# A table of vertical pixel pairs written twice in place of four times, and gathers of 128 rows in place of 112

### What is the reference?

```python
def corner(yi, xi, wgt):
    valid = (yi >= 0) & (yi < Hh) & (xi >= 0) & (xi < Ww)
    yc = jnp.clip(yi, 0, Hh - 1).astype(jnp.int32)
    xc = jnp.clip(xi, 0, Ww - 1).astype(jnp.int32)
    v = jax.vmap(lambda xb, yb, xb2: xb[:, yb, xb2])(x, yc, xc)
    return v * (wgt * valid.astype(x.dtype))[:, None]
...
sampled = _deform_sample(x, ys, xs) * msk[:, None]      # sum of four corners, 9 taps
out = jnp.einsum('bckhw,ock->bohw', sampled, weight.reshape(O, C, K))
...
x = x + _L0_conv_ref(_gn(x), ...)    # deformable layer
x = x + _L1_conv_ref(_gn(x), ...)    # Haar details, 1x1 convolution, batch norm, relu
```

### What was edited?

The entry of a pixel now holds that pixel and its lower neighbour only, 2 x 256 float32. Each piece is stored twice. A gather still copies 4096 bytes for each partition, beginning at the entry of its index, and so reads that entry and the next one; the four corners come in another order (upper left, lower left, upper right, lower right), and the weights are written in that order. The index buffers and the destination of the gathers have 128 partitions in place of 112; the indices of partitions 112 to 127 are set once, to one entry of the table, and nothing reads what they fetch.

```diff
--- before.py
+++ after.py
@@ -54,8 +54,8 @@
 TS = W + 2
 TR = NP * ROWS + 1
 TE = TR * TS
-WRITTEN = NP * 64
-ZEROS = 6
+WRITTEN = NP * 32
+ZEROS = 4
 GATHERS = K * NT
 SLOTS = 9
 SBUFS = 9
@@ -88,7 +88,7 @@
 
 def build(nc, x, xp, pw, pwb, dw, dwb, wdef, bias, wl1, gamma, beta, ident_in, sel_in, gavg_in, grid_in, out):
 
-    tables = [nc.dram_tensor(f"table{i}", (TE, 4, C), F32, kind="Internal").ap() for i in range(2)]
+    tables = [nc.dram_tensor(f"table{i}", (TE, 2, C), F32, kind="Internal").ap() for i in range(2)]
     x1_d = nc.dram_tensor("x1_d", (B, C, HW), F32, kind="Internal").ap()
     y_d = nc.dram_tensor("y_d", (B, C, HW), F32, kind="Internal").ap()
     x1_v = x1_d.rearrange("b (m p) n -> b p m n", p=P)
@@ -141,8 +141,8 @@
         idx_ring = sb("idx_ring", [TP, RING, GATHERS], U32)
         wt_ring = sb("wt_ring", [TP, RING, 4, GATHERS])
 
-        idx_a = sb("idx_a", [TP, NT, K], U32)
-        idx_b = sb("idx_b", [TP, NT, K], U32)
+        idx_a = sb("idx_a", [P, NT, K], U32)
+        idx_b = sb("idx_b", [P, NT, K], U32)
         wts = sb("wts", [TP, 3, NT, K])
         wts0 = sb("wts0", [TP, NT, K])
         slots_all = sb("slots", [P, SLOTS, 4, C])
@@ -201,6 +201,7 @@
         front_dve = sem("front_dve")
         idx_ready = sem("idx_ready")
         idx_staged = sem("idx_staged")
+        idx_padded = sem("idx_padded")
         slot_claimed = sem("slot_claimed")
 
         sp_passed, dve_passed, pe_passed = sem("sp_passed"), sem("dve_passed"), sem("pe_passed")
@@ -334,14 +335,10 @@
             for table in tables:
                 rows = table.rearrange("(r e) s c -> r e s c", e=TS)
                 for dy in range(2):
-                    for dx in range(2):
-                        span = rows[1 - dy:TR - dy, :, 2 * dy + dx, :]
-                        span = span[:, TS - 2:TS, :] if dx else span[:, 0:TS:TS - 1, :]
-                        sp.dma_start(span, zeros[0:TR - 1, :].rearrange("p (a c) -> p a c", a=1)
-                                     .broadcast_to((TR - 1, 2, C))).then_inc(zeroed, 16)
-                    sp.dma_start(rows[dy * (TR - 1), :, 2 * dy:2 * dy + 2, :],
-                                 zeros[0:TS, :].rearrange("p (a c) -> p a c", a=1).broadcast_to((TS, 2, C)))\
-                        .then_inc(zeroed, 16)
+                    span = rows[1 - dy:TR - dy, 0:TS:TS - 1, dy, :]
+                    sp.dma_start(span, zeros[0:TR - 1, :].rearrange("p (a c) -> p a c", a=1)
+                                 .broadcast_to((TR - 1, 2, C))).then_inc(zeroed, 16)
+                    sp.dma_start(rows[dy * (TR - 1), :, dy, :], zeros[0:TS, :]).then_inc(zeroed, 16)
 
             def load_piece(n):
 
@@ -359,15 +356,14 @@
 
                     sp.wait_ge(combined, (fb - 1) * (NG * GATHERS) + SLOTS)
                 for dy in range(2):
-                    for dx in range(2):
-                        rows = tables[fp].rearrange("(r e) s c -> r e s c", e=TS)
-                        span = rows[bass.ds(piece * ROWS + (1 - dy), ROWS), 1 - dx:1 - dx + W, 2 * dy + dx, :]
-                        sp.dma_start(span.rearrange("r e c -> e r c"), rows_t[:])\
-                            .then_inc(table_written[fp], 16)
+                    rows = tables[fp].rearrange("(r e) s c -> r e s c", e=TS)
+                    span = rows[bass.ds(piece * ROWS + (1 - dy), ROWS), 1:1 + W, dy, :]
+                    sp.dma_start(span.rearrange("r e c -> e r c"), rows_t[:])\
+                        .then_inc(table_written[fp], 16)
 
             def rows_stored(fb, piece, fp):
 
-                sp.wait_ge(table_written[fp], fb // 2 * WRITTEN + (piece * 64 + 64))
+                sp.wait_ge(table_written[fp], fb // 2 * WRITTEN + (piece * 32 + 32))
                 sp.sem_inc(rows_free, 1)
 
             def norm_image(b, fp):
@@ -481,7 +477,7 @@
                 def stage_indices(buf, n_staged):
 
 
-                    nc.gpsimd.tensor_copy(buf[:].rearrange("p t k -> p (t k)"),
+                    nc.gpsimd.tensor_copy(buf[0:TP].rearrange("p t k -> p (t k)"),
                                           idx_ring[:, bass.ds(ring, 1), :].rearrange("p a n -> p (a n)"))\
                         .then_inc(idx_staged, 1)
                     pool.wait_ge(idx_staged, g * 2 + n_staged)
@@ -497,7 +493,7 @@
                     pool.wait_ge(combined, after_combined(g, n - SLOTS))
                     pool.sem_inc(slot_claimed, 1)
                     pool.indirect_dma_start(
-                        slots[:, n % SLOTS, :, :].rearrange("p s c -> p (s c)"), None,
+                        slots_all[:, n % SLOTS, :, :].rearrange("p s c -> p (s c)"), None,
                         tables[bp].rearrange("e s c -> e (s c)"),
                         bass.IndirectOffsetOnAxis(ap=buf[:, t, k:k + 1], axis=0),
                     ).then_inc(gathered[n % SLOTS], 16)
@@ -506,6 +502,9 @@
                 pass
 
 
+            for buf in (idx_a, idx_b):
+                nc.gpsimd.memset(buf[:].rearrange("p t k -> p (t k)"), (ABOVE + 1) * TS + 1).then_inc(idx_padded, 1)
+            pool.wait_ge(idx_padded, 2)
             pool.wait_ge(setup_dve, SETUP_DVE)
             pool.wait_ge(zeroed, 2 * ZEROS * 16)
             schedule(pool, norm_image, second_image, step)
@@ -697,7 +696,7 @@
                 after(11)
                 for cy in range(2):
                     for cx in range(2):
-                        dst = wt_ring[:, bass.ds(ring, 1), 2 * cy + cx, :].rearrange("p a (t k) -> p (a t) k", t=NT)
+                        dst = wt_ring[:, bass.ds(ring, 1), 2 * cx + cy, :].rearrange("p a (t k) -> p (a t) k", t=NT)
                         last = nc.vector.tensor_tensor(dst, my[:, cy], (frac if cx else frac0)[:, :, K:2 * K],
                                                        ALU.mult)
                 last.then_inc(idx_ready, 1)
```

### Where does the old version spend its time?

How to read it: one execution, slowest core, us unless ns; L and a number is a source line. 1 busy time by engine, 2 the same in 40 slices (tenths; PEclk the granted TensorE clock), 3 DMA queues, 4 the chain that set the end, 5 groups by cost and what they waited for, 6 DMA issues and landing times.

```text
span 4762.7 us, 75600 instructions
## 1 busy us (share of the span) xinstructions
PE 3896.4 (82%) x16808; PEld 2632.7 (55%) x16808; DVE 3269.4 (69%) x8391; ACT 2116.5 (44%) x4523; POOL 2400.3 (50%) x2132
## 2 busy tenths in 40 slices
PE   4879898989898987888888898998889888777720
PEld 3746565656565665655565565665666555434410
DVE  3257787867776876677677777776777777777642
ACT  2344555444444454444454454544454544444322
POOL 0045555656555655565646555465656565555300
PEclk9889999989898998999999998998999898888865
DMA  5399999999999998999999998999999999999779
GB/s 150 93 260 293 304 313 279 296 269 264 261 283 257 288 271 244 274 262 265 259 263 290 258 290 255 296 263 269 259 268 288 273 264 260 252 263 273 215 268 360
DMA packets 452606, 1263.68 MB, mean 265 GB/s; under 512 B 44184, under 2 KB 190440, under 8 KB 452184
## 3 DMA queue, kind: packets, MB, share of 16 engines
q0 software_dynamic: 258048, 924.97, 71.6%
q1 hardware_dynamic: 194264, 335.91, 22.2%
HBM read 1064.67 MB, written 196.03 MB: 265 GB/s over the span
## 4 chain that ended last, share of the span: by engine, by line
DMA 37%; PE 24%; issue 19%; DVE 12%; ACT 4%; POOL 2%; SPq 1%; DVEq 1%; POOLq 0%; ACTq 0%
DMA slots<-table,idx_a 15%; DMA slots<-table,idx_b 13%; PE bank L1223 9%; PE bank L1151 9%; DVE comb L716 8%; DMA table<-rows_t 5%; POOL slots L499 2%; PE bank L1209 2%; DMA result<-x1img 2%; PE bank L1128 2%; ACT comb L930 1%; DMA result<-w_def 1%; PE bank L1275 1%; DVE ybuf L819 1%; PE bank L1186 1%
## 5 line engine op out<-in xcount | busy, mean ns | idle before, releaser
L716 DVE SCALAR_TENSOR_TENSOR comb<-slots,wts,comb 112x256 f32<-112x256 f32 x6048 | 2472.9, 479 | 934.6 <-ACT comb L930 799.7
L499 POOL DMA_INDIRECT slots<-table,idx_a x1120 | 1206.7, 1077 | 1389.1 <-DVE comb L716 907.9
L1223 PE MATMUL bank<-samp,w_def 128*128 128x448 f32 x4032 | 1775.7, 588 | 62.1 <-ACT samp L989 62.0
L930 ACT ACTIVATE comb<-slots,wts 112x256 f32<-112x256 f32 x2016 | 988.1, 509 | 1744.2 <-DMA slots<-table,idx_b 996.1
L499 POOL DMA_INDIRECT slots<-table,idx_b x896 | 1159.8, 1294 | 586.6 <-DVE comb L716 374.4
L1223 PEld LDWEIGHTS bank<-samp,w_def 128*128 128x128 f32 x4032 | 806.0, 210 | 753.0 <-issue 661.3
L1209 PE MATMUL bank<-ident,comb 112*128 112x112 f32 x4032 | 611.3, 286 | 429.5 <-ACT samp L989 275.8
L1209 PEld LDWEIGHTS bank<-ident,comb 112*128 112x128 f32 x4032 | 473.0, 151 | 623.5 <-issue 352.8
L1151 PE MATMUL bank<-win_h,w_zh 128*128 128x480 f32 x1568 | 664.4, 424 | 2.4 <-DVE win_l L643 2.4
L1151 PE MATMUL bank<-win_h,w_zl 128*128 128x480 f32 x1568 | 599.4, 382 | 0.0
L1151 PE MATMUL bank<-win_l,w_zh 128*128 128x480 f32 x1568 | 597.2, 381 | 0.0
(11 more groups left out here) (101 smaller groups left out, 1716.8 us busy)
## 6 DMA issues: line engine op xcount, KB each, us to landing
table<-rows_t SPq DMA_DIRECT2D x256, 448.0 KB
raw<-in_xp SPq DMA_DIRECT2D x65, 448.0 KB
ahead<-in_x SPq DMA_DIRECT2D x56, 448.0 KB, 14.3
xres<-in_x SPq DMA_DIRECT2D x56, 448.0 KB, 11.7
x_d<-x1img SPq DMA_DIRECT2D x56, 448.0 KB
y_d<-ybuf SPq DMA_DIRECT2D x112, 224.0 KB, 8.0
slots<-y_d SPq DMA_DIRECT2D x32, 784.0 KB, 7.4
slots<-table,idx_a POOLq DMA_INDIRECT x1120, 10.7
```

The costliest lines, as they stand in the source:

```text
L499: pool.indirect_dma_start(slots[:, n % SLOTS, :, :].rearrange("p s c -> p (s c)"), None, tables[bp].rearrange("e s c -> e (s c)"), bass.In ...
L716: nc.vector.scalar_tensor_tensor(comb[:, n % SBUFS, :], slots[:, n % SLOTS, corner, :], wts[:, corner - 1, t, k:k + 1], comb[:, n % SBUFS, ...
L930: nc.scalar.mul(comb[:, n % SBUFS, :], slots[:, n % SLOTS, 0, :], wts0[:, t, k:k + 1])\
L1223: ins = nc.tensor.matmul(out_ps[m][:, 0:GP], w_def[:, c, k, m * P:(m + 1) * P], samp[:, k % 2, c, :], start=(k == 0 and c == 0), stop=(k = ...
```

### How fast was the old version?

| what | before |
|---|---|
| median of 3 runs | 4754.65 us |
| the profiled execution's own span | 4762.7 us |
| TensorE matmuls busy | 3896.4 us (82%) |
| VectorE busy | 3269.4 us (69%) |
| GpSimd busy | 2400.3 us (50%) |
| ScalarE busy | 2116.5 us (44%) |
| DMA moved | 1263.68 MB, mean 265 GB/s |
| chain that ended last, by what it stood at | DMA 37%, PE 24%, issue 19%, DVE 12%, ACT 4% |

### What was expected?

The ring of nine gather slots together with TensorE was taken to set the pace; the rows added nothing, and half of the stores' 180 to 220 us, 110 us, came off, giving 4645 us, between 4400 and 5030 us.

### Faster or slower?

Run time went down by 4.9%.

The changed kernel takes 4492.41 us (4483.73 to 4495.91) against 4742.52 us (4686.8 to 4766.95) before: a ratio of 0.9507, 95% interval 0.942 to 0.9595, so 4.9% faster. The ratios leave out two slow runs that the medians hold (4766.95 us of the kernel before, 4678.21 us of a kernel further down), so the gain is 250 us by medians and about 235 us by this ratio.

A forecast was written before the change was run, and what follows sets the result against it.

The forecast's parts named there:

- Some engines carry more rows than others, so filling up costs nothing: In the gathers: going from 112 to 128 rows adds nothing to the fullest DMA engine, so only the stores' saving stays.
- the way to the slower side: In the gathers: 112 rows lie evenly on engines and DMA time bounds, about 5025 us; slower by over 2% had chance 0.33.
- The term of +487 us of DMA time for the rows: In the gather queue: 16 rows on 112, evenly spread, grow its 71.6% by a seventh, 10% of the span, 487 us.
- the one on waiting: In the gathers: bytes alone don't set their rate, and the DMA share near 1 at 260 GB/s holds waiting; no size given.
- By bytes 180 us of DMA time for the halved stores, with small packets perhaps 220: In the table stores: 128 of 256 go, 59 MB of their queue's 335.91 MB, saving 180 to 220 us of DMA time.
- I count half of it, since TensorE is close behind: Where the gathers run: half of the 180 to 220 us saved counts, 110 us, since TensorE is close behind.

The follow-up runs named there:

- a kernel further down: The changed kernel (table of pairs, two stores) but with gathers of 112 rows: 4607.17 us (4604.43 to 4678.21), ratio 0.9684.

### Why the prediction named the right side and missed the size

The prediction was 4645 us, faster by 110 us, with 128 rows costing nothing and half of the stores' DMA time coming back. Measured were 4492.41 us, 250 us faster, more than twice the forecast gain. The direction was earned by the stores: with their halving alone the kernel was already 3.2% faster. That the unread rows would add to the gain was not foreseen.

**The main cause, not in the prediction: with 128 rows in a gather each packet of it is quicker.** (A packet here is one row of 4096 bytes.) The median 4096-byte packet of a gather went from 244 to 159 ns. With the 16 rows added alone (table and stores as before) it was 159 ns too, the kernel took 4559.86 us against 4753.44, 4.2% less, and the time from issue to landing fell from 10.2 to 7.0 us. With the table of pairs and its halved stores alone, and 112 rows, it stayed at 242 ns. The gathers' own engine time for all 2016 of them was 3410 us with 112 rows, 2941 us with 128.

**"Some engines carry more rows than others, so filling up costs nothing": wrong mechanism, and this is the step that failed.** The prediction sized the rows at zero; alone they brought 194 us. With 112 rows 16 or more packets were in flight for 81% of the time between 400 and 4100 us, and the mean DMA share of the 16 engines was 0.98 from 350 to 4480 us: no group of engines stood idle for want of rows. The spread was even as far as the trace tells (it names no engine), as in the case that the prediction priced as the way to the slower side (5025 us); but that case multiplied 71.6% by 8/7 at an unchanged packet time, and the packet time is what changed. The term of +487 us of DMA time for the rows measured -496 us (3410 to 2914 us with the rows alone).

The sentence in it that was right is the one on waiting: a share near 1 at 260 GB/s, beside 309 GB/s elsewhere, said that a packet's duration was not fixed by its bytes. The packets held one another up: with 1 or 2 in flight the median was 160 ns before, with 16 in flight 246 ns; with 128 rows it was 159 ns in both. Transfers of the other queue felt it too: packets of 3584 bytes took 199 ns before with a gather's packet in flight and 142 without one, and 140 in both cases after. So packets in flight together lengthen one another with 112 rows. Where they meet is not shown by any run here.

The Trainium skill has a candidate. Its page "DMA: Bandwidth & Descriptors", section "The descriptor swizzle", says that a transfer to 128 partitions is handed out so that each engine writes the partitions of one SBUF port only. The times of 128-row gathers agree with it (159 ns at any number in flight); no run here shows to which partitions an engine wrote with 112 rows, or in the two runs with gathers cut to 96 and 64. "SBUF — State Buffer", section "Door 1: The DMA port swizzle (why `[64,N]` ≈ `[32,N]`)", says that partitions 32 apart share a port and that the first 64 partitions reach only half of the ports. By that, 64 rows spread over all 16 engines would put two engines on each of 8 ports. With 64 rows 39% of the gathers' packets took 150 to 159 ns and 21% took 300 to 339 ns, about twice as long, which fits with it without proving it.

**"By bytes 180 us of DMA time for the halved stores, with small packets perhaps 220": right.** With the pairs alone the DMA time of both queues fell from 3410 + 1057 = 4467 us to 3433 + 816 = 4249 us, 218 us less.

**"I count half of it, since TensorE is close behind": near.** With the pairs alone the kernel took 4607.17 us against 4753.44: 146 us for 218, two thirds.

**Why the two parts don't add up.** Alone they give ratios of 0.9581 and 0.9684, whose product is 0.928; together they gave 0.9507. By medians the rows are worth 194 us on the old table and 115 us on the new one (4607.17 to 4492.41), the stores 146 us and 67 us (4559.86 to 4492.41); the 4492.41 us are of another occasion, on which the kernel before took 4742.52 us in place of 4753.44, so the two smaller figures may be some 11 us off. The DMA time of both queues fell by about 760 us in all (4467 to 2941 + 768 = 3709) and the kernel by 250. TensorE took over much of the pace from the gathers: on the chain that ended last it rose from 24% to 38% and DMA fell from 37% to 15%. The same stretch, 2000 to 3000 us, in the kernel before:

```profile
2000.00:3000.00 1000.00, 874.68 (x3820) 594.34 (x3819) 720.61 (x1892) 465.13 (x1021) 572.48 (x487) 0.92 0.97 268
```

and in the changed kernel:

```profile
2000.00:3000.00 1000.00, 920.93 (x4141) 626.70 (x4140) 779.86 (x2044) 502.48 (x1111) 658.00 (x528) 0.96 0.86 308
```

(busy us and count of TensorE matmuls, weight loads, VectorE, ScalarE, GpSimd; then the granted clock, the DMA share and GB/s). Matmuls are busy 921 us of 1000, and their idle time went from 125 to 79. With gathers of only 64 rows, which leave three sevenths of the sampling out, the same stretch had 927 us and a DMA share of 0.70, and the kernel took 4413.58 us: taking away 18% of the remaining DMA time (3709 to 3035 us) gave only 1.8% more.

**A term that nobody counted: the clock.** Over the span the matmuls' busy time fell from 3896.4 to 3806.1 us for the same 16808 instructions, while the granted clock of the span rose from 0.903 to 0.926 of full speed. Of the 273 us between the two profiled executions (4762.7 and 4489.7) 90 are matmuls that ran shorter, and 183 are idle time of TensorE that went (866.3 to 683.6 us). In the stretches above the clock stands higher where TensorE idles less (0.92 at 875 us busy, 0.96 at 921, 0.97 at 927); which of the two leads was not tried.

### What carries over to other kernels?

A DMA share near 1 doesn't say that the bytes are at the limit: here it was 0.97 at 268 GB/s before and 0.86 at 308 GB/s after. Look at how long one packet takes, and compare packets of the same size at few and at many in flight: when they are longer at many, they hold one another up. Here a gather to 128 partitions moved a seventh more bytes in a seventh less engine time than one to 112, and rows that nobody reads were the larger part of the gain. Saved DMA time came back only in part: 218 us gave 146 us, and about 760 us gave 250 us, because TensorE was close behind.

### What did the runs show of the hardware that was not expected?

- A gathered row of 4096 bytes took 159 ns (median) in gathers of 128 rows, 242 to 245 ns in gathers of 112 or 96, and 215 ns in gathers of 64, there in two heaps at 159 and about 320 ns.
- The gathers slowed others too: packets of 3584 bytes of plain transfers, whose code did not change, had a median of 199 ns while a packet of a 112-row gather was in flight and 142 ns while none was (180 ns over all), and 140 ns in either case with gathers of 128 rows.
- A few packets remain long with 128 rows: the 99th percentile was 752 ns (455 before), which holds the mean at 181 ns. Its cause is open.
